# New orders of the queues, the first tile's products by halves, and 26 unread transposes, in a decoder layer with experts

### What is the reference?

```python
xn = layernorm(x)
Wdkv = xn @ latent_w + latent_b                     # keys and values, one for all heads
q = einsum('btc,hcl->bhtl', xn, Wd_w) + Wd_b        # 16 heads of 72
y = softmax(causal(q @ Wdkv.T / 4)) @ Wdkv
x1 = x + y.reshape(b, t, 16 * 72) @ out_w + out_b
x2 = x1 + sigmoid(layernorm(x1)) * wkv(ctx, ctx, w, u)   # forward and backward scans
h = layernorm(x2)
top2, weights = sparsemixer(h @ router_w.T)         # two of 8 experts for each of 2048 tokens
out = x2 + sum(weights * (silu(h @ w_gate.T) * (h @ w_up.T)) @ w_down.T)
```

### Which lines change?

Four things are changed. The tables of steps of all five queues are put in other orders from beginning to end (the steps are the same); of these only the lines of TensorE and GpSimd at the end of attention are shown. The first half of the first tile's gate and up products no longer issues the three matmuls of each product together: the groups with high halves alone come first, and each group waits only for the half that it reads. Before the second row transpose stand 13 transposes of the identity that nobody reads; before three of the last group's four transposes of normalised rows stand 4, 5 and 4 more. They write a bank of the probabilities' transposes, which is free then.

```diff
...
-    Y.60 O.14.1 O.15.0 O.14.2 Y.61 T.62 O.14.3 Y.62 T.63 O.15.1 Y.63 O.15.2 O.15.3 tg.0 tx.3.3.0.2.0 tx.3.3.0.2.1 tg.1 up.0.0 tx.3.3.2.2.0
-    tx.3.3.2.2.1 tg.2 lg.3.0.4.0 lg.3.0.4.2 up.0.1 r3.3.0.4 up.1.0 up.1.1 tg.3 up.2.0 dn.0 up.2.1 dn.1 tg.4 up.3.0 up.3.1 up.4.0 up.4.1 tg.5 dn.2 dn.3
...
+    T.60 S.63 Y.59 T.61 Y.60 O.14.0 O.14.1 Y.61 T.62 O.15.0 O.14.2 O.14.3 Y.62 T.63 O.15.1 Y.63 O.15.2 O.15.3 tx.3.3.0.2.0 tg.0 tx.3.3.0.2.1 tg.1
+    up.0.0 tx.3.3.2.2.0 tg.2 tx.3.3.2.2.1 lg.3.0.4.0 lg.3.0.4.2 up.0.1 r3.3.0.4 up.1.0 up.1.1 dn.0 tg.3 up.2.0 up.2.1 dn.1 tg.4 up.3.0 up.3.1 up.4.0
...
-    N.62 N.63 gtk.0 gtk.1 gw.0.0 gw.0.1 lxg.0 rs.3.3.0.2 gw.0.2 lxg.1 gtk.2 rs.2.3.2.2 lxg.2 rs.3.3.2.2 lxg.3 lxg.4 r4.3.0.4.0.0 r4.3.0.4.0.2
...
+    rs.2.3.0.2 N.62 N.63 gtk.0 gtk.1 gw.0.0 gw.0.1 gw.0.2 gtk.2 lxg.0 lxg.1 rs.3.3.0.2 rs.2.3.2.2 lxg.2 rs.3.3.2.2 lxg.3 lxg.4 r4.3.0.4.0.0
...
@@ -837,15 +838,19 @@
                 if tr2_free[s]:
                     pe.wait_ge(*tr2_free[s])
 
-            def idle_products(n):
+            def idle_products(n, bank=YB):
+
 
                 pe.wait_ge(s_cpool, POOLC["ident"])
                 for _ in range(n):
-                    e.transpose(YB[:, 0:128], ident[:, :], ident[:, :])
+                    e.transpose(bank[:, 0:128], ident[:, :], ident[:, :])
 
             def transpose_xn(kind, g, b0, nb, k):
                 if (kind, g, b0, k) == (1, 0, 0, 0):
                     idle_products(40)
+                if (kind, g) == (3, 3) and (b0, k) != (0, 0) and ORDER.index(("tx", kind, g, b0, nb, k)) > ORDER.index(("Y", NU - 1)):
+                    pe.wait_ge(s_pt, NU)
+                    idle_products({(0, 1): 4, (2, 0): 5, (2, 1): 4}[b0, k], PTB)
                 pe.wait_ge(s_xn, 2 * nth("xn", kind, g, b0, nb - 2))
                 pe.wait_ge(s_cpool, POOLC["ident"])
                 bank = xt_bank(kind, g, k)
@@ -973,6 +978,9 @@
                 p.then_inc(s_rank, 1)
 
             def transpose_rows(j):
+                if j == 1:
+                    pe.wait_ge(s_pt, NU)
+                    idle_products(13, PTB)
                 pe.wait_ge(s_xg[j % NX], 16 * gathered(j))
                 if j:
                     pe.wait_ge(s_gtlo, min(j, NBIG))
@@ -988,6 +996,9 @@
                 p.then_inc(s_tg, 1)
 
             def gate_up(j, n):
+                if (j, n) == (0, 0):
+                    first_gate_up()
+                    return
                 w, x_ = WF[j % 2], GT[j % 2]
                 gate = w[:, :, 0:1024].rearrange("p a (k f) -> p a k f", k=2)
                 up = w[:, :, 1024:2048].rearrange("p a (k f) -> p a k f", k=2)
@@ -1005,6 +1016,33 @@
                         for k in range(2):
                             p = mm3(bank[:, TW * q:TW * q + TW], lambda a: m[:, a, k, 128 * fc:128 * fc + 128], lambda a: x_[:, a, k, :], k == 0, k == 1)
                     p.then_inc(s_up, 1)
+
+            def first_gate_up():
+
+                w, x_ = WF[0], GT[0]
+                gate = w[:, :, 0:1024].rearrange("p a (k f) -> p a k f", k=2)
+                up = w[:, :, 1024:2048].rearrange("p a (k f) -> p a k f", k=2)
+                pe.wait_ge(s_gthi, 1)
+                pe.wait_ge(s_exp, 4 * NU)
+                pe.wait_ge(s_pt, NU)
+                pe.wait_ge(s_whi[0], 1)
+                group_of_four(GP[0], gate, x_, 0, 0)
+                pe.wait_ge(s_whi[1], 1)
+                group_of_four(UP[0], up, x_, 0, 0)
+                pe.wait_ge(s_wlo[0], 1)
+                group_of_four(GP[0], gate, x_, 1, 0)
+                pe.wait_ge(s_gtlo, 1)
+                group_of_four(GP[0], gate, x_, 0, 1, last=True).then_inc(s_up, 1)
+                group_of_four(UP[0], up, x_, 0, 1)
+                pe.wait_ge(s_wlo[1], 1)
+                group_of_four(UP[0], up, x_, 1, 0, last=True).then_inc(s_up, 1)
+
+            def group_of_four(bank, m, x_, a, b, last=False):
+                for q in range(2):
+                    for k in range(2):
+                        p = e.matmul(bank[:, TW * q:TW * q + TW], m[:, a, k, 128 * q:128 * q + 128], x_[:, b, k, :], start=(a, b, k) == (0, 0, 0),
+                                     stop=last and k == 1, skip_group_check=True)
+                return p
 
             def rest_gate_up(j):
 
```

More of the change, by code:

```diff
@@ L198 @@
 SYNC_STEPS = """
[L199 to L206, removed]
@@ L207 @@
-    lw.21.1 lw.21.0 lw.20.2 lw.21.2 lw.22.1 lw.22.0 lw.22.2
+    xl.1 ctx.0 q.0.0 q.0.1 q.0.2 q.0.3 q.0.4 xl.2 ow q.1.0 q.1.1 q.1.2 q.1.3 q.1.4 xl.3 ctx.1 Y.1 Y.3 Y.5 Y.7 q.2.0 q.2.1 ctx.2 q.2.2 q.2.3 q.2.4 Y.9
+    Y.11 Y.13 Y.15 q.3.0 q.3.1 Y.17 q.3.2 q.3.3 q.3.4 q.4.0 q.4.1 ctx.3 Y.19 Y.21 q.4.2 Y.23 q.4.3 q.4.4 Y.25 Y.27 Y.29 Y.31 q.5.0 q.5.1 q.5.2 q.5.3
+    xd.0.0.4 Y.33 q.5.4 Y.35 Y.37 Y.39 q.6.0 q.6.1 q.6.2 q.6.3 Y.40 out.0.0.4 out.1.0.4 Y.41 Y.42 q.6.4 q.7.0 Y.43 Y.44 Y.45 Y.46 Y.47 Y.48 q.7.1
@@ new lines @@
+    q.7.2 xd.1.0.4 q.7.3 q.7.4 Y.49 Y.50 Y.51 Y.52 Y.53 Y.54 owh Y.55 Y.56 Y.57 Y.58 xd.2.0.4 Y.59 lw.2.0 lw.1.2 lw.1.0 lw.1.1 lw.2.1 ltk.3 ltk.4
+    lw.2.2 lw.3.1 lw.3.0 out.2.0.4 out.3.0.2 out.3.2.2 lw.4.0 xd.3.0.2 xd.3.2.2 lw.4.1 lw.5.0 ltk.5 ltk.6 lw.3.2 ltk.7 ltk.8 lw.6.0 ltk.9 ltk.10
+    lw.5.1 lw.6.1 ltk.11 ltk.12 ltk.13 lw.4.2 lw.5.2 ltk.14 lw.7.0 lw.8.0 ltk.15 ltk.16 lw.7.1 ltk.17 ltk.18 lw.8.1 lw.6.2 lw.7.2 lw.9.1 lw.9.0 ltk.19
+    lw.10.0 lw.10.1 lw.11.0 lw.8.2 lw.11.1 lw.9.2 lw.12.1 lw.12.0 lw.13.0 lw.10.2 lw.11.2 lw.13.1 lw.14.1 ltk.20 lw.14.0 lw.12.2 lw.13.2 lw.15.0
@@ L208 @@
+    lw.17.0 lw.16.0 lw.15.1 lw.14.2 lw.17.1 lw.16.1 lw.15.2 lw.16.2 lw.18.1 lw.17.2 ltk.21 lw.18.0 lw.18.2 lw.19.0 lw.20.0 lw.19.1 lw.19.2 lw.20.1
+    lw.21.0 lw.21.1 ltk.22 lw.22.0 lw.20.2 lw.21.2 lw.22.2 lw.22.1
 """
 TENSOR_STEPS = """
-    tx.1.0.0.2.0 tx.1.0.0.2.1 q.0.0 q.0.1 q.0.2 tx.1.0.2.2.0 tx.1.0.2.2.1 kt.0 q.0.3 va.0 q.0.4 q.1.0 S.0 S.1 q.1.1 S.2 S.3 T.0 q.1.2 q.1.3 T.1 q.1.4
-    Y.0 tx.1.1.0.4.0 S.4 S.5 Y.1 T.2 S.6 T.3 tx.1.1.0.4.1 S.7 wb.0.0 Y.2 S.8 q.2.0 Y.3 T.4 q.2.1 Y.4 T.5 q.2.2 kt.1 T.6 q.2.3 Y.5 S.9 O.0.0 O.0.1 S.10
@@ L213 @@
[L213 to L220, removed]
@@ L225 @@
-    tx.3.3.2.2.1 tg.2 lg.3.0.4.0 lg.3.0.4.2 up.0.1 r3.3.0.4 up.1.0 up.1.1 tg.3 up.2.0 dn.0 up.2.1 dn.1 tg.4 up.3.0 up.3.1 up.4.0 up.4.1 tg.5 dn.2 dn.3
-    tg.6 up.5.0 up.5.1 tg.7 up.6.0 up.6.1 dn.4 tg.8 dn.5 up.7.0 up.7.1 up.8.0 tg.9 up.8.1 dn.6 tg.10 up.9.0 up.9.1 dn.7 up.10.0 up.10.1 tg.11 dn.8
-    tg.12 up.11.0 dn.9 tg.13 up.11.1 up.12.0 up.12.1 tg.14 dn.10 dn.11 up.13.0 up.13.1 dn.12 up.14.0 up.14.1 tg.15 dn.13 tg.16 up.15.0 up.15.1 dn.14
-    tg.17 up.16.0 up.17.0 dn.15 dn.16 tg.18 dn.17 tg.19 up.18.0 tg.20 up.19.0 dn.18 dn.19 tg.21 up.20.0 tg.22 up.21.0 up.22.0 dn.20 dn.21 dn.22
+    tx.1.0.0.2.0 tx.1.0.0.2.1 q.0.0 q.0.1 tx.1.0.2.2.0 tx.1.0.2.2.1 q.0.2 kt.0 va.0 q.0.3 q.0.4 S.0 S.1 q.1.0 q.1.1 S.2 q.1.2 T.0 q.1.3 S.3 S.4 q.1.4
@@ new lines @@
+    S.5 T.1 tx.1.1.0.4.0 Y.0 Y.1 T.2 S.6 T.3 tx.1.1.0.4.1 Y.2 S.7 S.8 wb.0.0 q.2.0 Y.3 T.4 q.2.1 Y.4 T.5 q.2.2 O.0.0 kt.1 S.9 S.10 Y.5 T.6 q.2.3 T.7
+    Y.6 S.11 T.8 wb.0.1 S.12 O.0.1 Y.7 q.2.4 T.9 Y.8 S.13 T.10 Y.9 O.0.2 O.0.3 q.3.0 S.14 S.15 T.11 Y.10 va.1 q.3.1 T.12 S.16 Y.11 S.17 O.1.0 O.1.1
+    T.13 Y.12 O.1.2 O.1.3 T.14 Y.13 S.18 O.2.0 q.3.2 T.15 O.2.1 S.19 tx.1.2.0.4.0 Y.14 T.16 wb.1.0 S.20 S.21 Y.15 q.3.3 O.2.2 Y.16 q.3.4 T.17 O.2.3
+    tx.1.2.0.4.1 O.3.0 O.3.1 q.4.0 S.22 O.3.2 O.3.3 T.18 Y.17 q.4.1 kt.2 T.19 wb.1.1 S.23 Y.18 T.20 q.4.2 Y.19 S.24 T.21 Y.20 S.25 S.26 T.22 Y.21
@@ new lines @@
+    O.4.0 q.4.3 O.4.1 T.23 Y.22 q.4.4 S.27 T.24 O.4.2 S.28 S.29 Y.23 T.25 q.5.0 Y.24 va.2 T.26 S.30 Y.25 T.27 S.31 O.4.3 Y.26 O.5.0 S.32 wb.2.0 T.28
+    Y.27 T.29 O.5.1 O.5.2 Y.28 q.5.1 S.33 T.30 O.5.3 Y.29 q.5.2 T.31 Y.30 S.34 Y.31 S.35 q.5.3 T.32 tx.3.0.0.4.0 O.6.0 O.6.1 tx.3.0.0.4.1 q.5.4
+    lg.0.0.4.0 lg.0.0.4.2 S.36 S.37 Y.32 T.33 O.6.2 T.34 O.6.3 Y.33 O.7.0 r3.0.0.4 S.38 tx.1.3.0.4.0 T.35 wb.2.1 Y.34 tx.1.3.0.4.1 O.7.1 T.36 O.7.2
+    O.7.3 Y.35 T.37 S.39 S.40 q.6.0 Y.36 T.38 S.41 Y.37 S.42 S.43 q.6.1 T.39 Y.38 kt.3 T.40 q.6.2 Y.39 S.44 q.6.3 T.41 O.8.0 O.8.1 O.8.2 va.3 S.45
@@ new lines @@
+    Y.40 q.6.4 Y.41 T.42 S.46 O.8.3 q.7.0 S.47 T.43 O.9.0 T.44 O.9.1 Y.42 O.9.2 Y.43 O.9.3 S.48 S.49 T.45 Y.44 O.10.0 O.10.1 tx.3.1.0.4.0 T.46 Y.45
+    q.7.1 T.47 S.50 tx.3.1.0.4.1 Y.46 O.10.2 O.10.3 T.48 Y.47 T.49 lg.1.0.4.0 lg.1.0.4.2 Y.48 O.11.0 S.51 S.52 O.11.1 O.11.2 O.11.3 q.7.2 T.50 S.53
+    T.51 S.54 Y.49 q.7.3 Y.50 T.52 q.7.4 T.53 S.55 S.56 Y.51 r3.1.0.4 Y.52 S.57 S.58 Y.53 T.54 O.12.0 tx.3.2.0.4.0 Y.54 tx.3.2.0.4.1 T.55 lg.2.0.4.0
+    wb.3.0 lg.2.0.4.2 Y.55 T.56 S.59 S.60 r3.2.0.4 Y.56 T.57 O.12.1 O.12.2 O.12.3 wb.3.1 O.13.0 O.13.1 T.58 S.61 S.62 Y.57 O.13.2 O.13.3 Y.58 T.59
@@ new lines @@
+    T.60 S.63 Y.59 T.61 Y.60 O.14.0 O.14.1 Y.61 T.62 O.15.0 O.14.2 O.14.3 Y.62 T.63 O.15.1 Y.63 O.15.2 O.15.3 tx.3.3.0.2.0 tg.0 tx.3.3.0.2.1 tg.1
+    up.0.0 tx.3.3.2.2.0 tg.2 tx.3.3.2.2.1 lg.3.0.4.0 lg.3.0.4.2 up.0.1 r3.3.0.4 up.1.0 up.1.1 dn.0 tg.3 up.2.0 up.2.1 dn.1 tg.4 up.3.0 up.3.1 up.4.0
```

(39 more changed lines are left out.)

58 lines of the change are left out of this document (28 added, 30 removed).

### Where does the old version spend its time?

How to read it: one execution, slowest core, us unless ns; L and a number is a source line. 1 busy time by engine, 2 the same in 40 slices (tenths; PEclk the granted TensorE clock), 3 DMA queues, 4 the chain that set the end, 5 groups by cost and what they waited for, 6 DMA issues and landing times.

```text
span 517.3 us, 10883 instructions
## 1 busy us (share of the span) xinstructions
PE 489.7 (95%) x3432; PEld 431.6 (83%) x3432; DVE 363.2 (70%) x1199; ACT 336.3 (65%) x949; POOL 318.1 (61%) x278
## 2 busy tenths in 40 slices
...
GB/s 149 188 182 126 95 112 92 68 65 106 35 108 134 5 88 57 74 119 107 93 116 131 70 282 189 202 132 204 269 312 244 208 245 179 316 239 291 288 21 1
...
## 3 DMA queue, kind: packets, MB, share of 16 engines
...
q0 software_dynamic: 9040, 10.93, 11.0%
...
## 4 chain that ended last, share of the span: by engine, by line
PE 66%; DMA 9%; POOL 8%; issue 6%; DVE 4%; ACT 3%; POOLq 1%; SPq 1%; DVEq 0%; ACTq 0%
PE P L829 21%; PE P L922 8%; PE PO L945 8%; PE P L904 8%; PE PO L829 7%; PE P L912 5%; DMA out<-X,TK 3%; POOL EB L1781 3%; POOL xs L1824 2%; DMA cxa<-xd,TK 2%; POOL out L1876 2%; DMA out<-Y,TK 1%; PE P L1021 1%; PE P L844 1%; DMA cxa<-ctxin 1%
## 5 line engine op out<-in xcount | busy, mean ns | idle before, releaser
L1781 POOL TENSOR_TENSOR EB<-EB,small 128x512 f32<-128x512 f32 x64 | 74.8, 1178 | 69.4 <-DVE small L1380 69.2
L1147 ACT ACTIVATE EB<-EB,small 128x128 f32<-128x128 f32 x256 | 99.1, 395 | 12.0 <-DVE small L1375 11.9
L829 PE MATMUL P<-GT,WF 128*128 128x256 f32 x768 | 99.6, 290 | 0.9 <-issue 0.5
L829 PEld LDWEIGHTS P<-GT,WF 128*128 128x128 f32 x768 | 96.5, 198 | 1.7 <-issue 1.2
L904 PEld LDWEIGHTS P<-KT,qT 72*128 72x128 f32 x512 | 62.7, 192 | 9.9 <-issue 7.0
L1375 DVE CUSTOM_DVE_ANT_0 EB<-P,later 128x128 f32<-128x128 f32 x256 | 58.4, 283 | 16.7 <-PE P L912 9.7
L904 PE MATMUL P<-KT,qT 72*128 72x128 f32 x512 | 65.2, 275 | 1.5 <-DVE small L1375 1.5
L922 PE MATMUL P<-PT,V 128*72 128x512 f32 x128 | 65.9, 596 | 0.1
L945 PE MATMUL PO<-Ow,zP 128*128 128x256 f32 x270 | 65.4, 380 | 0.2 <-DVE X L1398 0.2
L1152 ACT ACTIVATE PT<-P 128x512 f32<-128x512 f32 x64 | 37.6, 588 | 37.4 <-PE P L912 37.4
L1838 POOL DMA_INDIRECT cxa<-xd,TK x39 | 47.4, 1216 | 17.6 <-issue 10.3
...
## 6 DMA issues: line engine op xcount, KB each, us to landing
...
```

The costliest lines, as they stand in the source:

```text
L829: r = e.matmul(o, lt(a), rt_(b), start=start and n == 0, stop=stop and n == 2, skip_group_check=skip)
L1147: e.activation(EB[i][:, j, :], EB[i][:, j, :], ACT.Exp, scale=-1.0, bias=NM[i][:, j:j + 1], accum_out=SM[i][:, j:j + 1]).then_inc(s_exp, 1)
L1781: e.tensor_tensor(EB[i][:, :, :], EB[i][:, :, :], SM[i].unsqueeze(2).broadcast_to([128, 4, 128]), ALU.mult).then_inc(s_prob, 1)
```

### How long did it take before?

| what | value |
|---|---|
| time, three runs | 518.77, 523.65, 524.82 us; median 523.65 us |
| the profiled execution | 518.96 us, span 517.3 us |
| TensorE (PE) busy | 489.7 us, 95% of the span |
| VectorE (DVE), ScalarE (ACT), GpSimd (POOL) busy | 70%, 65%, 61% |
| chain that ended last | PE 66%, DMA 9%, POOL 8% |
| mean granted clock of TensorE | 0.982 |

### Faster or slower?

Change in run time: +1.2%.

The kernel after takes 528.7 us (median of 10 runs, 525.42 to 531.41), before 522.3 us in the same comparison (median of 10). The ratio is 1.0121, with a 95% interval of 1.0085 to 1.0157: slower by some 6.3 us, inside 2% but clear of zero. The profiled execution took 526.29 us, its span is 524.7 us; one further execution of 532.9 us is on record and not among the ten. A ratio here is taken from the fast runs of its comparison and need not equal the quotient of the two medians.

A forecast was written before the change was run, and what follows sets the result against it. TensorE was taken as attention's limit. About 1.5 us net at the passage into the experts plus 1 to 2 us from other orders, called 3 to 4 us off 523.65, gave 520.0 us; 8 times in 10 between 513 and 525.5.

The forecast's parts named there:

- TensorE is the limit in attention: Attention stage: TensorE busy for all 51 us between 104 and 155 us, with every other engine below it.
- the new orders would give 0 to 2 us in attention: Attention: new queue orders can only shift small waits, gaining 0 to 2 us, with no certain sign readable.
- other orders 1 to 2 us more: Orders other than those at the passage into the experts: 1 to 2 us of gain, added to about 1.5 us there.
- GpSimd's order would cost 1 us: Passage into the experts: both first gathers go ahead of the small step feeding the last normalisation; 1 us charged.
- the padding would give back 3.4 us of clock and cost 1 us: Passage into the experts: unread transposes in gaps keep the clock up, some 3.4 us; 1 us charged for overrunning waits.
- The first term, 1.67 us: Behind the second row transpose: 24 products take 4.78 us at clock 0.59, 3.11 us at full clock.
- The second term, 1.70 us: Just after the 0.95 us wait for ranks: a 7.40 us stretch at clock 0.77 would take 5.70 us at full clock.
- the high halves first gain nothing: First expert products: no gain by itself, as they start behind the second row transpose, not behind a split of weights.
- The way to the other side, 528 us: Strongest counter-case: gathers land later, padding adds to the path, attention loses a few waits' worth; ends near 528 us.

### Why was the prediction wrong?

A gain of some 3 to 4 us was forecast, 520.0 us; the kernel took 528.7 us, 6.3 us more than before. The main cause is the new orders of the queues, in both halves of the kernel. With the orders alone and the old code it was 1.36% slower (0.32 to 2.4); with the new code alone it was unchanged, 519.56 us against 519.63. The new orders up to the end of attention alone cost 1.06%, and those behind it alone 1.08%.

- **That TensorE is the limit in attention: right.** With 295.68 us busy of the 304.66 us up to the end of attention, a wait added there moves the end. All gaps of that stretch add up to 8.6 us before and 11.7 us after.
- **That the new orders would give 0 to 2 us in attention, and other orders 1 to 2 us more: this is the step that failed.** The sign was unread, as the text said itself, and then a gain was booked all the same. With the new attention orders alone attention ended at 310.57 us in place of 304.66 and the kernel took 525.99 us against 519.63. TensorE met six waits of 3.4 us in all for VectorE's copy of the mix ahead, which it never had before, and 3.1 us for the second normalised rows at the start. Putting those six mixes later on TensorE took 2.2 us of their waits away and made the kernel slower, 529.42 us: as much waiting came back for probabilities, queries and the split rows. Which of the five queues' orders starts it isn't settled; no queue's order in attention was run without the others'.
- **That GpSimd's order would cost 1 us: the mechanism was right and the size was three times too small.** A power of 0.7 us that feeds the last normalisation stood behind both gathers. With only the orders behind attention new, its input was there at 296.84 us and it ran at 307.64, and TensorE was idle for 4.36 us. With GpSimd's ten handover steps as before, and all else kept, it ran at 301.76 us, TensorE waited 1.11 us for the rows, and the ratio fell from 1.0108 to 1.0046: 0.62% of 520 us, 3.2 us. One gather's issue of 1.85 us was looked at and 1 us charged. But the step was moved behind two more gather issues, 1.42 and 0.95 us, and behind the issues of two more loads, and ran 5.9 us later. The Trainium skill, in "GPSIMD Engine Reference", section "When to use GPSIMD", says that a DMA issued there has its descriptors generated by cores of GpSimd itself. This trace fits it: four gather issues take 1.06, 1.54, 1.42 and 0.95 us of GpSimd, and the power starts at the end of the last.
- **That the padding would give back 3.4 us of clock and cost 1 us: the clock rose, the time did not fall.** This step failed too, in taking time lost to the clock for time lost to the kernel. With the code alone the mean granted clock over the executions was 0.987 (10 of them) against 0.980 (25 of the kernel before), yet the ratio was 1.0021 (0.9983 to 1.0059). The first term, 1.67 us, lies where TensorE is not what is waited for: in the trace of before the first 24 products end at 315.16 us, and the normalised rows that TensorE takes next come only at 314.97 us, from ScalarE, behind its casts of a load of weights. In the whole change these products did take 3.12 us, and then TensorE waited 1.20 us for such rows, and the next 24 took 4.61 us in place of 3.11. The second term, 1.70 us, is a stretch of 48 products that took 7.50 us in the trace of before. It took 6.00 us in the traces of all other kernels, five of which have no padding, so it is no measure of what padding gives. The cost was not where it was charged: with the code alone TensorE still waited behind each group of unread transposes (0.31, 2.19, 0.52 and 0.34 us). In the whole change two groups of four do stand on the chain that ended last, with 0.85 and 0.44 us.
- **That the high halves first gain nothing: not contradicted.** With the code alone the first products again start right behind the second row transposes, at 310.83 us, and the kernel gained nothing. It wasn't run without the padding.
- **Of the experts nothing was charged.** The new orders there brought waits of 1.42 us for a hidden half (HR) and 2.34 us for a gate (SG). All gaps behind the ranks add up to 4.5 us, before 2.2. With GpSimd's handover steps put back the two were still there, 1.42 and 2.78 us, and so was 0.46% of time. That the one makes the other was not run.
- **The sum itself.** Its terms as written, 3.4 less 1 and less 1, and 1 to 2, make 2.4 to 3.4 us, not 3 to 4; that is small beside the miss.
- **The way to the other side, 528 us, came nearest, in one of its three parts.** Attention's added waits were there. The gathers' lateness was not waited for: the wait of 3.12 us for a gather is gone in the whole change, and the normalised rows are waited for instead. And the code with the padding cost nothing that could be measured.

The two halves, 1.06% and 1.08%, add up to 2.1%, and the whole change cost 1.21% (0.85 to 1.57). The orders alone, at 0.32 to 2.4%, are too loosely known to say whether the code makes up for a part of it. A reading that fits the traces, not shown by a run of its own, is that the halves overlap: GpSimd's late step is waited for only from the end of attention on, so where attention ends later, the wait is shorter. It was 4.36 us with attention ending at 305.39 us, 2.61 at 309.23, and 1.67 at 313.06.
